# Attention stage of a perceiver block: weights of the next head group loaded at another point of SyncE's queue, GpSimd's key scale ahead of the pair sum, constant key rows written by DMA

## The chip, the cores and the metric

The kernel runs on one core of one Trainium2 chip. The metric is device time in microseconds (us) of one execution; lower is better. The kernel before took 886.54 us, the median of 3 runs (886.12 to 886.61). The execution that the profiler recorded took 888.15 us, of which its span is 886.4 us.

## The reference, cut to what matters

The input `x` (256 x 512) goes through cross attention to a context of 4096 tokens x 256, then a state space block, then a mixture of experts; each adds to `x`. Only the attention is touched:

```python
q = _ln((x @ Wq + bq).reshape(b, s1, H, HD), qn_w, qn_b)      # 16 heads of 32
kv = cat([y_main @ Wk + bk, y_main @ Wv + bv]).reshape(b, s2, H, 2 * HD)
k = _ln(kv[..., :HD], kn_w, kn_b)                             # each key of 32: (k - mean) * rstd * w + b
v = kv[..., HD:]
ctx = softmax(q @ k.T * SCALE) @ v                            # 256 queries, 4080 keys
```

The last 16 tokens of the context are keys of a second small attention, so the large one must mask them.

## The kernel before, in words

`attend` works on four groups of four heads (`NG` = 4, `G` = 4); head `h` of group `g` has the number n = 4g + h. There are 4096 keys in 8 blocks of 512 (`NB`), and a head takes 16 units of 256 keys (`UN`). Each engine has its own program; they meet at semaphores alone, and each engine and each DMA queue takes its instructions in the order written.

For a unit u of a head TensorE makes the scores (`scores`, L965) out of a stack of keys (`k_stack`, 99 rows: keys in a high part, a low part and the high part again, 96 rows, then three constant rows) and the queries (`q_group`, of which the last three rows carry minus the row maximum in three parts); ScalarE takes the exponential (L759) into one of six `probs` buffers; TensorE multiplies with the values (`weighted`, L978). For the sums of the softmax GpSimd adds the exponentials of two units (`probs_pair_sum`, L705, two buffers), and TensorE multiplies that by ones (`sums`, L988). TensorE does weighted and sums in batches at u = 5, 9, 13 and at u = 1 of the next head: pair sums 1 and 2 of a head are read at u = 9, 3 and 4 at u = 13, 5 and 6 at u = 1 of the next head, and 7 and then that head's own 0 at u = 5. A pair sum waits for the sum two before it, as there are two buffers. In the same units TensorE makes the scores of the next head once more for the row maxima (`max_unit`, L949), which VectorE reduces (L830); at u = 13 VectorE makes the maximum out of them and casts it into parts (`minus_max`, L835, L837, L839), at u = 14 TensorE turns it (`turn_max`, L955), and at u = 15 VectorE copies it into `q_group` (L844).

Beside group g the keys and values of group g + 1 are made, at fixed units t = 16h + u of the 64 in a group. Sixteen projections (`project`, L925) stand at t = 6, 8, 11, 14, ... 42, 46, and read `w_group` and, on VectorE, `b_group`, both loaded by `load_group_weights` (L88, L89). Each pair of projections is a block: ScalarE squares it one unit after its second projection, VectorE sums the squares two units after (L802), and GpSimd makes the reciprocal root three units after, in `key_scale`: an addition (L678) and a power (L681). Those third units are t = 11, 17, 22, 27, 33, 37, 42, 49 for blocks 0 to 7. VectorE multiplies the keys by it (`norm`, L807) at t = 21, 25, 29, 34, 38, 43, 47, 51, TensorE turns the block one unit later (L936), ScalarE and VectorE make the high and the low part (L734, L735, L814), and SyncE's queue copies them into a stack (`stack_high` L598, `stack_low` L603) in four chunks c.

GpSimd walks over units in pairs 2j, 2j + 1. For each pair it waits for the exponentials and makes the pair sum; then come the key scales whose unit lies in this pair. SyncE's queue in `group(g, more)` holds first the weights of group g + 1, then the stacks of heads 2 and 3, then the four chunks of head 0 of the next group, then the values and the stacks of its head 1. Group 0's keys are made ahead of all (a prologue), with all four bits of work following each other; there GpSimd writes the constant rows of both stacks after its eight key scales, with memsets (L691, L693, L695), and TensorE waits for them (`rows`, 8) before the first `turn_max`.

Of the kernel before, what the change touches and what calls it, by code (L numbers as in the profile page):

```python
# [20 lines left out]
QT = LQ // P  # L21
# [3 lines left out]
NDCA = 16  # L25
# [3 lines left out]
HD = 32  # L29
G = 4  # L30
NG = H // G
NB = 8
TB = LK // P // NB
BK = TB * P
KEYS = LK - NDCA
# [4 lines left out]
def two_part(t):  # L40

    return t.bitcast(F32)
# [44 lines left out]
def load_group_weights(sp, keep, w_scr, b_scr, g):  # L87
    sp.dma_start(two_part(keep.wg[:]), w_scr[:, :, :, bass.ts(g, 2 * P)]).then_inc(keep.wg_in, 16)  # L88
    sp.dma_start(keep.bg[:], b_scr[:, bass.ts(g, 2 * P)]).then_inc(keep.wg_in, 16)  # L89


def load_head_queries(sp, keep, q_scr, g, h):

    sp.dma_start(two_part(keep.qg[0:3 * HD, h, :]), q_scr[:, bass.ds(g * G + h, 1), :].rearrange("p h l -> p (h l)")).then_inc(keep.q_in[h], 16)


NO_KEY = -2.0 ** 99
# [389 lines left out]
def after_attention(keep):  # L487

    room = keep.vnew[:].rearrange("p t n -> p (t n)")
    wo = room[:, 0:MC * DM].rearrange("p (c n) -> p c n", c=MC)  # L490
    x = room[:, MC * DM + NG * LQ:].rearrange("p (t n) -> p t n", t=QT)
    return wo, room[:, MC * DM:MC * DM + NG * LQ], x


def attend(nc, io, keep, q_scr, w_scr, b_scr, d_scr):
# [5 lines left out]
    with ExitStack() as ctx:  # L501
        p = Pools(nc, ctx)
# [5 lines left out]
        kst = [p.sb(f"k_stack{i}", [3 * HD + 3, LK], F32R) for i in range(2)]  # L508
# [12 lines left out]
        mp = p.sb("minus_max_parts", [P, QT, 3], F32R)  # L521
# [3 lines left out]
        epst = p.sb("k_eps", [P, TB * G])  # L525
        krs = p.sb("k_rstd", [P, KS, TB * G])
        ones = p.sb("ones_hd", [P, HD])
        ps_e = [p.ps(f"ps_e{i}", [P, 2 * LQ]) for i in range(2)]
        ps_m = [p.ps(f"ps_m{i}", [P, BK]) for i in range(2)]
        ps_o = [p.ps(f"ps_o{i}", [P, 2 * LQ]) for i in range(2)]  # L530
# [3 lines left out]
        KVB, KTB = [ps_kv, ps_o[0]], [ps_kt, ps_o[1]]  # L534
        ring = [ps_kv, ps_kt]

        names = ("rows kv_ps kv_evac v_evac ksq_ready kss_ready kvar_pool kpow_ready kn_ready kt_ps kthi_ready "
                 "ktf_ready ktlo_ready ms_ready mx_ready nm_ready mp_hi mp_ready mt_ps qm_ready es_ready p_ready pv_ready "
                 "pair_ready sum_ready o_ready f_ready og_ready rden_ready cx_ready")
        s = {n: p.sem(n) for n in names.split()}  # L540
# [4 lines left out]
        UN = LK // P // 2  # L545
        MXU = QT * NB
        HV = 2 * NB
        NC4 = NB // 2
# [33 lines left out]
        def block_at(t, lag):  # L582

            done = [HALF_AT[2 * b + 1] + lag for b in range(NB)]
            return done.index(t) if t in done else None
# [7 lines left out]
        def stack_high(sp, h, c):  # L593

            ks = slice(c * 2 * BK, (c + 1) * 2 * BK)
            hr = slice(h * HD, (h + 1) * HD)
            for row in (0, 2 * HD):
                sp.dma_start(two_part(kst[h % 2][row:row + HD, ks]), two_part(kth[hr, ks])).then_inc(kst_in[h % 2][c], 16)  # L598

        def stack_low(sp, h, c):  # L600
            ks = slice(c * 2 * BK, (c + 1) * 2 * BK)
            hr = slice(h * HD, (h + 1) * HD)
            sp.dma_start(two_part(kst[h % 2][HD:2 * HD, ks]), two_part(ktl[hr, ks])).then_inc(kst_in[h % 2][c], 16)  # L603

        def stack(sp, h, c):
            stack_high(sp, h, c)
            stack_low(sp, h, c)
# [5 lines left out]
        @block.sync  # L613
        def _(sp):
            tiles = LK // P // NC4

            def copy_v(c):
                part = slice(c * tiles, (c + 1) * tiles)
                sp.dma_start(v[:, part, :], vnew[:, part, :]).then_inc(v_in[c], 16)

            def group(g, more):
                es = g * G * UN
                if more:
                    sp.wait_ge(s["kv_ps"], (g + 1) * HV)
                    load_group_weights(sp, keep, w_scr, b_scr, g + 1)
                for h in (2, 3):
                    for c in range(NC4):
                        sp.wait_ge(s["es_ready"], es + (h - 2) * UN + 4 * (c + 1))
                        stack(sp, h, c)
                    if more:  # L630
                        load_head_queries(sp, keep, q_scr, g + 1, h - 2)
                if more:
                    for c in range(NC4):

                        sp.wait_ge(s["es_ready"], es + 2 * UN + 4 * (c + 1))
                        sp.wait_ge(s["kthi_ready"], (g + 1) * NB + 2 * (c + 1))
                        stack_high(sp, 0, c)
                        sp.wait_ge(s["ktlo_ready"], (g + 1) * NB + 2 * (c + 1))
                        stack_low(sp, 0, c)
                    sp.wait_ge(s["es_ready"], es + 3 * UN)  # L640
                    load_head_queries(sp, keep, q_scr, g + 1, 2)
                    for c in range(NC4):
                        sp.wait_ge(s["pv_ready"], es + 3 * UN + 4 * (c + 1))
                        copy_v(c)
                        stack(sp, 1, c)
                    sp.wait_ge(s["es_ready"], es + 4 * UN)
                    load_head_queries(sp, keep, q_scr, g + 1, 3)

            for c in range(NC4):
                sp.wait_ge(s["kthi_ready"], 2 * (c + 1))  # L650
                stack_high(sp, 0, c)
                sp.wait_ge(s["ktlo_ready"], 2 * (c + 1))
                stack_low(sp, 0, c)
            for c in range(NC4):
                stack(sp, 1, c)
            group(0, True)
            for g in range(1, NG - 1):
                group(g, True)

            for c in range(NC4):  # L660
                sp.wait_ge(v_in[c], (NG - 1) * 16)
            wo, dca, x = after_attention(keep)
            sp.wait_ge(keep.d_out, 16)
            sp.dma_start(dca, d_scr).then_inc(keep.dca_in, 16)
            sp.dma_start(wo, io["L0_xattn_Wo"].rearrange("(c p) n -> p c n", p=P)).then_inc(keep.wo_in, 16)
            sp.dma_start(x, io["x"].rearrange("o (t p) d -> p (o t) d", p=P)).then_inc(keep.xb_in, 16)
            group(NG - 1, False)

        @block.gpsimd
        def _(pool):  # L670
            for n, (t, value) in enumerate(((epst[:], 1e-6), (mhalf[:], -0.5))):
                pool.memset(t, value).then_inc(s["kvar_pool"], 1)
                pool.wait_ge(s["kvar_pool"], n + 1)
            def key_scale(gp, b):

                at = gp * NB + b
                pool.wait_ge(s["kss_ready"], at + 1)
                pool.tensor_tensor(kv[:, b, :], kv[:, b, :], epst[:], ALU.add).then_inc(s["kvar_pool"], 1)  # L678
                pool.wait_ge(s["kvar_pool"], at + 3)
                wait(pool, "kn_ready", at - KS + 1)  # L680
                pool.tensor_tensor(krs[:, b % KS, :], kv[:, b, :], mhalf[:], ALU.pow).then_inc(s["kpow_ready"], 1)  # L681

            for b in range(NB):
                key_scale(0, b)
            pool.wait_ge(s["kpow_ready"], NB)
            pool.memset(ones[:], 1.0).then_inc(s["rows"], 1)
            pool.memset(two_part(mp[:, :, 0:1]), 1.0).then_inc(s["rows"], 1)

            for i in range(2):
                pool.wait_ge(s["rows"], 3 * i + 2)  # L690
                pool.memset(two_part(kst[i][3 * HD:, :]), 1.0).then_inc(s["rows"], 1)  # L691
                pool.wait_ge(s["rows"], 3 * i + 3)
                pool.memset(two_part(kst[i][3 * HD:3 * HD + 1, 0:KEYS]), 0.0).then_inc(s["rows"], 1)  # L693
                pool.wait_ge(s["rows"], 3 * i + 4)
                pool.memset(two_part(kst[i][3 * HD:3 * HD + 1, KEYS:]), NO_KEY).then_inc(s["rows"], 1)  # L695
            pool.wait_ge(s["rows"], 8)

            for n in range(NG * G):
                g, h = divmod(n, G)
                for j in range(UN // 2):  # L700

                    pair = n * UN // 2 + j
                    pool.wait_ge(s["p_ready"], n * UN + 2 * j + 2)
                    wait(pool, "sum_ready", pair - 1)
                    pool.tensor_tensor(prs[:, pair % 2, :], probs(n * UN + 2 * j), probs(n * UN + 2 * j + 1), ALU.add).then_inc(s["pair_ready"], 1)  # L705
                    for t in (h * UN + 2 * j, h * UN + 2 * j + 1):
                        if g + 1 < NG and block_at(t, 3) is not None:
                            key_scale(g + 1, block_at(t, 3))

        @block.scalar  # L710
        def _(act):
# [185 lines left out]
        def _(pe):  # L897
# [138 lines left out]
            for k in range(FIRST_MAX + MXU):  # L1036
# [3 lines left out]
                    turn(0, at(k, TURN), True)  # L1040
                if 0 <= k - FIRST_MAX < MXU:
                    max_unit(0, 0, 0, k - FIRST_MAX)
            pe.wait_ge(s["rows"], 8)
            turn_max(0)
            pe.wait_ge(s["kthi_ready"], NB)
            group(0, True)
# [1036 lines left out]
```

## Time and profile before

| | |
|---|---|
| median of 3 runs | 886.54 us |
| the profiled execution, its span | 888.15 us, 886.4 us |
| TensorE matmuls busy | 710.2 us, 80% |
| VectorE busy | 519.7 us, 59% |
| ScalarE busy | 363.3 us, 41% |
| GpSimd busy | 308.5 us, 35% |
| attention stage | some 77 to 553 us of the span |
| mean granted clock of TensorE | 0.899 of full speed |

Busy time of TensorE counts matmuls as they are shown, and one that runs at the lower clock counts longer. A gap in a row of TensorE stands in brackets at the end of its line, with the instruction that ended it. A DMA has two times: that of its issue on SyncE's queue (a row of SPq), and its landing, which shows only as the end of a wait. In the parts of the page that cut the span into 40 slices, a slice is 22.2 us.

### The profile page before, as it was taken

The numbers are of one execution on the slowest core, as the hardware profiler recorded it, in microseconds if no ns is written. First come the engines' busy times: TensorE is split into PE (matmuls) and PEld (weight loads), VectorE is DVE, ScalarE is ACT, GpSimd is POOL, SyncE is SP. The second block draws the span as 40 slices with busy tenths as digits, with TensorE's granted clock in tenths as the row PEclk, the third lists the DMA queues.
The fourth block names the chain that finished last, engine by engine and source line by source line (L and its number), as shares of the span: only waits on it lengthen the run. The fifth ranks groups of instructions, "written<-read, shape, count | busy, mean of one in ns | idle before, by whom it ended". The sixth has DMA issues, their size and how long they took to land. (4 is left out here: it accounts for less than half of the span.)

```text
span 886.4 us, 14122 instructions
## 1 busy us (share of the span) xinstructions
PE 710.2 (80%) x5129; PEld 539.8 (61%) x5129; DVE 519.7 (59%) x934; ACT 363.3 (41%) x678; POOL 308.5 (35%) x246
## 2 busy tenths in 40 slices
PE   2757848998789987799969997566969649999997
PEld 2446726775457764577735553356844538888886
DVE  3863676685537764477746750418583366666664
ACT  1341433565435653456635554105451123334330
POOL 2010883685546774356754555003010200000000
PEclk9976957998899997899979999768989669999999
DMA  9621053221352311632118510212650122433300
GB/s 309 234 72 43 18 113 95 60 59 36 102 158 65 71 37 54 187 76 58 42 27 241 152 28 1 40 47 71 205 157 1 15 72 89 130 103 98 98 1 24
DMA packets 47292, 77.32 MB, mean 87 GB/s; under 512 B 15024, under 2 KB 27328, under 8 KB 47008
## 3 DMA queue, kind: packets, MB, share of 16 engines
q1 hardware_dynamic: 45328, 73.78, 29.7%
q10 hardware_dynamic: 1904, 2.74, 0.9%
q8 instruction: 37, 0.61, 0.3%
q14 instruction: 23, 0.19, 0.1%
HBM read 39.80 MB, written 5.24 MB: 51 GB/s over the span
## 5 line engine op out<-in xcount | busy, mean ns | idle before, releaser
L705 POOL TENSOR_TENSOR probs_pair_sum<-probs 128x512 f32<-128x512 f32 x128 | 169.0, 1335 | 170.5 <-PE ps_o L988 165.5
L830 DVE TENSOR_REDUCE row_max<-ps_m 128x1 f32<-128x512 f32 (+1 forms) x256 | 168.4, 682 | 80.3 <-PE ps_m L949 79.1
L759 ACT ACTIVATE probs<-ps_e 128x512 f32<-128x512 f32 x256 | 148.2, 597 | 142.8 <-PE ps_e L965 140.0
L949 PE MATMUL ps_m<-k_stack,q_group 96*128 96x512 f32 (+1 forms) x256 | 117.0, 470 | 13.5 <-DVE row_max L830 8.9
L965 PE MATMUL ps_e<-q_group,k_stack 99*128 99x256 f32 x512 | 114.6, 308 | 13.6 <-DVE q_group L844 9.6
L965 PEld LDWEIGHTS ps_e<-q_group,k_stack 99*128 99x128 f32 x512 | 93.7, 200 | 44.0 <-issue 14.0
L681 POOL TENSOR_TENSOR k_rstd<-k_var,minus_half 128x16 f32<-128x16 f32 x32 | 93.9, 2933 | 2.5
L978 PE MATMUL ps_o<-probs,v 128*32 128x256 f32 x1024 | 82.0, 410 | 0.0
L949 PEld LDWEIGHTS ps_m<-k_stack,q_group 96*128 96x128 f32 x256 | 51.0, 205 | 46.0 <-DVE row_max L830 21.2
L925 PE MATMUL ps_kv<-w_group,ctx_T_hi 128*128 128x256 f32 x232 | 45.3, 300 | 11.5 <-DMA b_group<-b_scratch 8.9
L988 PE MATMUL ps_o<-probs_pair_sum,ones_hd 128*32 128x256 f32 x512 | 52.7, 395 | 0.8 <-POOL probs_pair_sum L705 0.8
L978 PEld LDWEIGHTS ps_o<-probs,v 128*32 128x32 f32 x1024 | 31.7, 115 | 25.8 <-issue 6.9
L925 PEld LDWEIGHTS ps_kv<-w_group,ctx_T_hi 128*128 128x128 f32 x232 | 37.5, 205 | 14.1 <-DMA b_group<-b_scratch 9.6
L925 PE MATMUL ps_kt<-w_group,ctx_T_hi 128*128 128x256 f32 x216 | 39.1, 283 | 0.0
L807 DVE TENSOR_TENSOR x<-k_centred,k_rstd 128x512 f32<-128x512 f32 x32 | 25.9, 811 | 16.2 <-POOL k_rstd L681 16.2
L1818 ACT ACTIVATE gate_T_hi<-ps_wt 128x352 fp32r<-128x352 f32 x32 | 13.3, 462 | 46.9 <-PE ps_wt L1800 46.6
L925 PEld LDWEIGHTS ps_kt<-w_group,ctx_T_hi 128*128 128x128 f32 x216 | 32.0, 190 | 0.3
L814 DVE TENSOR_TENSOR k_T_lo<-x,k_T_hi 128x512 fp32r<-128x512 f32 x32 | 23.8, 742 | 10.4 <-ACT k_T_hi L735 10.1
L988 PEld LDWEIGHTS ps_o<-probs_pair_sum,ones_hd 128*32 128x32 f32 x512 | 19.6, 115 | 15.5 <-issue 4.8
L797 DVE TENSOR_TENSOR k_centred<-ps_kv,b_group 128x256 f32<-128x256 f32 x29 | 12.3, 423 | 28.2 <-PE ps_kv L925 27.5
L1266 DVE TENSOR_TENSOR w_in_T_lo<-ps_wt,w_in_T_hi 128x512 fp32r<-128x512 f32 x18 | 12.4, 686 | 26.7 <-ACT w_in_T_hi L1215 26.7
L1825 DVE TENSOR_TENSOR gate_T_lo<-ps_wt,gate_T_hi 128x352 fp32r<-128x352 f32 x32 | 15.4, 518 | 21.4 <-ACT gate_T_hi L1818 21.3
(348 smaller groups left out, 1390.4 us busy)
## 6 DMA issues: line engine op xcount, KB each, us to landing
k_stack<-k_T_hi SPq DMA_DIRECT2D x128, 128.0 KB, 2.4
k_stack<-k_T_lo SPq DMA_DIRECT2D x64, 128.0 KB, 2.5
v<-v_new SPq DMA_DIRECT2D x12, 512.0 KB, 4.5
down_rows<-L_ffn_down_proj_w SPq DMA_DIRECT2D x8, 704.0 KB, 7.3
w_in_rows<-L_attn_W_in SPq DMA_DIRECT2D x18, 256.0 KB, 2.7
ctx_in<-ctx SPq DMA_DIRECT2D x8, 512.0 KB, 12.4
gate_rows<-L_ffn_gate_proj_w SPq DMA_DIRECT2D x8, 512.0 KB, 3.8
up_rows<-L_ffn_up_proj_w SPq DMA_DIRECT2D x8, 512.0 KB, 5.0
```

The source lines that it names most:

```text
L681: pool.tensor_tensor(krs[:, b % KS, :], kv[:, b, :], mhalf[:], ALU.pow).then_inc(s["kpow_ready"], 1)
L705: pool.tensor_tensor(prs[:, pair % 2, :], probs(n * UN + 2 * j), probs(n * UN + 2 * j + 1), ALU.add).then_inc(s["pair_ready"], 1)
L759: act.activation(probs(i), ps_e[u % 2][:], ACT.Exp).then_inc(s["p_ready"], 1)
L807: dve.tensor_tensor(kn.rearrange("p t (h d) -> p (t h) d", d=HD), kc[:, b % KR], bc(krs[:, b % KS, :], 2, HD), ALU.mult).then_inc(s["kn_re ...
L814: dve.tensor_tensor(ktl[:, ks], ktf, two_part(kth[:, ks]), ALU.subtract).then_inc(s["ktlo_ready"], 1)
L830: dve.reduce_max(mx[:, t, kb:kb + 1], ps_m[u % 2][:, 0:keys_in(kb)], AX.X).then_inc(s["mx_ready"], 1)
L925: last = pe.matmul(bank[:, t * 2 * P:(t + 1) * 2 * P], a[:, c, tok], wg[:, w, c, :], start=i == 0, stop=i == len(passes) - 1)
L949: pe.matmul(ps_m[u % 2][:, 0:m], qg[0:3 * HD, h, t * P:(t + 1) * P], kst[h % 2][0:3 * HD, kb * BK:kb * BK + m], start=True, stop=True).the ...
L965: last = pe.matmul(ps_e[u % 2][:, t * LQ:(t + 1) * LQ], kst[h % 2][:, ks:ks + P], qg[:, h, :], start=True, stop=True)
L978: last = pe.matmul(ps_o[h % 2][row:row + HD, 0:LQ], v[:, 2 * u + t, h * HD:(h + 1) * HD], pr[:, (n * UN + u) % PR, t, :], start=u < 2, sto ...
L988: last = pe.matmul(ps_o[h % 2][row:row + HD, LQ:], ones[:], prs[:, pair % 2, t * LQ:(t + 1) * LQ], start=False, stop=j >= UN // 2 - 2, ski ...
L1825: dve.tensor_tensor(lo, keep.ps_t[(j * NT + n) % 2][0:r, 0:w], two_part(hi), ALU.subtract).then_inc(keep.wt_lo, 1)
```

## The change

Three edits in `attend`:

1. `load_group_weights` of the next group leaves the head of `group`. Group 1's weights are loaded after the four stack chunks of head 0 in the prologue and before those of head 1. The weights of group g + 2 are loaded in `group(g)` just before the last chunk (c = 3) of the next group's head 0 stack, behind waits for all projections of group g + 1 (`kv_ps`) and for their evacuation by VectorE (`kv_evac`).
2. On GpSimd the key scales of a pair of units stand ahead of the pair sum of the same units.
3. The three constant rows of both stacks come by eight DMAs from small tiles, which GpSimd fills at the start of the stage before its first key scale; TensorE waits for `rows` 5 and `rows_in` 128.

```diff
+        zrow = p.sb("no_mask", [KEYS // 34, 34])
+        nrow = p.sb("masked", [1, NDCA])
             def group(g, more):
                 es = g * G * UN
-                if more:
-                    sp.wait_ge(s["kv_ps"], (g + 1) * HV)
-                    load_group_weights(sp, keep, w_scr, b_scr, g + 1)
...
                 if more:
                     for c in range(NC4):
 
+                        if c == NC4 - 1 and g + 2 < NG:
+                            sp.wait_ge(s["kv_ps"], (g + 2) * HV)
+                            sp.wait_ge(s["kv_evac"], (g + 2) * HV)
+                            load_group_weights(sp, keep, w_scr, b_scr, g + 2)
                         sp.wait_ge(s["es_ready"], es + 2 * UN + 4 * (c + 1))
                         sp.wait_ge(s["kthi_ready"], (g + 1) * NB + 2 * (c + 1))
                         stack_high(sp, 0, c)
...
+            sp.wait_ge(s["rows"], 5)
+            for i in range(2):
+                for row in (1, 2):
+                    sp.dma_start(two_part(kst[i][3 * HD + row:3 * HD + row + 1, :]), ones[:]).then_inc(s["rows_in"], 16)
+                sp.dma_start(two_part(kst[i][3 * HD:3 * HD + 1, 0:KEYS]), zrow[:]).then_inc(s["rows_in"], 16)
+                sp.dma_start(two_part(kst[i][3 * HD:3 * HD + 1, KEYS:]), nrow[:]).then_inc(s["rows_in"], 16)
             for c in range(NC4):
                 sp.wait_ge(s["kthi_ready"], 2 * (c + 1))
                 stack_high(sp, 0, c)
                 sp.wait_ge(s["ktlo_ready"], 2 * (c + 1))
                 stack_low(sp, 0, c)
+            sp.wait_ge(s["kv_ps"], HV)
+            sp.wait_ge(s["kv_evac"], HV)
+            load_group_weights(sp, keep, w_scr, b_scr, 1)
             for c in range(NC4):
                 stack(sp, 1, c)
...
+            pool.memset(ones[:], 1.0).then_inc(s["rows"], 1)
+            pool.memset(zrow[:], 0.0).then_inc(s["rows"], 1)
+            pool.memset(nrow[:], NO_KEY).then_inc(s["rows"], 1)
+            for t in range(QT):
+                pool.memset(two_part(mp[:, t, 0:1]), 1.0).then_inc(s["rows"], 1)
             for b in range(NB):
                 key_scale(0, b)
-            pool.wait_ge(s["kpow_ready"], NB)
-            pool.memset(ones[:], 1.0).then_inc(s["rows"], 1)
-            pool.memset(two_part(mp[:, :, 0:1]), 1.0).then_inc(s["rows"], 1)
-            for i in range(2):
-                pool.wait_ge(s["rows"], 3 * i + 2)
-                pool.memset(two_part(kst[i][3 * HD:, :]), 1.0).then_inc(s["rows"], 1)
...
                     pair = n * UN // 2 + j
+                    for t in (h * UN + 2 * j, h * UN + 2 * j + 1):
+                        if g + 1 < NG and block_at(t, 3) is not None:
+                            key_scale(g + 1, block_at(t, 3))
                     pool.wait_ge(s["p_ready"], n * UN + 2 * j + 2)
                     wait(pool, "sum_ready", pair - 1)
                     pool.tensor_tensor(prs[:, pair % 2, :], probs(n * UN + 2 * j), probs(n * UN + 2 * j + 1), ALU.add).then_inc(s["pair_ready"], 1)
-                    for t in (h * UN + 2 * j, h * UN + 2 * j + 1):
-                        if g + 1 < NG and block_at(t, 3) is not None:
-                            key_scale(g + 1, block_at(t, 3))
...
-            pe.wait_ge(s["rows"], 8)
+            pe.wait_ge(s["rows"], 5)
+            pe.wait_ge(s["rows_in"], 16 * 8)
```

## Rows read from the trace of the kernel before

**Rows 1.** Waits of TensorE, whole span: total us, times, longest us.

```profile
PE ps_kt L936 <- DVE x L807: 12.9, 4, 3.9
PE ps_kv L936 <- DVE x L807: 9.0, 6, 2.3
PE ps_kv L925 <- DMA b_group<-b_scratch: 8.9, 2, 5.1
```

**Rows 2.** Timeline at 120-136 us: start, length, instruction, count, [idle before <-what ended it].

```profile
130.93 3.53 DVE L837 CAST minus_max_parts<-minus_max 128x2 fp32r<-128x2 f32 x1
130.94 3.49 POOL L693 MEMSET k_stack<- 1x4080 f32 x1
134.80 0.58 PE L955 MATMUL ps_m<-ident,minus_max_parts 128*3 128x128 f32 x2 [4.82 <-DVE minus_max_parts L839]
```

**Rows 3.** Timeline at 181-211 us, VectorE's cast beside GpSimd.

```profile
183.14 1.56 POOL L705 TENSOR_TENSOR probs_pair_sum<-probs 128x512 f32<-128x512 f32 x1 [1.43 <-PE ps_o L988]
183.66 1.06 DVE L837 CAST minus_max_parts<-minus_max 128x2 fp32r<-128x2 f32 x1
210.22 0.17 DVE L837 CAST minus_max_parts<-minus_max 128x2 fp32r<-128x2 f32 x1
```

**Rows 4.** Timeline at 203-218 us, block 6 of group 1.

```profile
203.60 0.68 DVE L802 TENSOR_REDUCE k_var<-k_sq 128x16 f32<-128x512 f32 x1
203.05 3.02 POOL L705 TENSOR_TENSOR probs_pair_sum<-probs 128x512 f32<-128x512 f32 x2 [0.40 <-PE ps_o L988]
212.42 2.91 POOL L681 TENSOR_TENSOR k_rstd<-k_var,minus_half 128x16 f32<-128x16 f32 x1
215.36 1.75 DVE L807 TENSOR_TENSOR x<-k_centred,k_rstd 128x512 f32<-128x512 f32 x1 [1.27 <-POOL k_rstd L681]
217.16 1.11 PE L936 MATMUL ps_kv<-ident,x 128*128 128x128 f32 x4 [2.29 <-DVE x L807]
```

**Rows 5.** Timeline at 220-232 us, block 7 of group 1.

```profile
222.00 3.03 POOL L705 TENSOR_TENSOR probs_pair_sum<-probs 128x512 f32<-128x512 f32 x2 [5.45 <-PE ps_o L988]
228.23 0.69 DVE L807 TENSOR_TENSOR x<-k_centred,k_rstd 128x512 f32<-128x512 f32 x1 [3.73 <-POOL k_rstd L681]
228.98 1.11 PE L936 MATMUL ps_kt<-ident,x 128*128 128x128 f32 x4 [3.93 <-DVE x L807]
```

**Rows 6.** Timeline at 212-257 us: weights of group 2 and where they are waited for.

```profile
212.61 0.42 DVE L797 TENSOR_TENSOR k_centred<-ps_kt,b_group 128x256 f32<-128x256 f32 x1 [2.02 <-PE ps_kt L925]
232.57 1.14 SPq L598 DMA_DIRECT2D k_stack<-k_T_hi  x2
251.17 0.62 SPq L89 DMA_DIRECT2D b_group<-b_scratch  x1
256.64 0.74 PE L925 MATMUL ps_kv<-w_group,ctx_T_hi 128*128 128x256 f32 x2 [3.87 <-DMA b_group<-b_scratch]
```

**Rows 7.** Stretches: length, busy us (x) of PE, PEld, DVE, ACT, POOL, PEclk, DMA, GB/s.

```profile
217.16:224.00 6.84, 6.74 (x40) 4.31 (x40) 3.22 (x6) 3.02 (x5) 2.00 (x2) 0.60 0.00 0
228.98:236.00 7.02, 6.22 (x40) 3.78 (x40) 3.80 (x7) 3.97 (x7) 2.56 (x2) 0.73 0.17 37
256.64:262.00 5.36, 5.36 (x30) 5.23 (x31) 1.71 (x3) 1.42 (x3) 0.00 (x0) 0.68 0.17 38
331.75:338.00 6.25, 5.99 (x40) 3.86 (x40) 3.47 (x6) 3.07 (x6) 1.95 (x2) 0.73 0.00 0
342.95:352.00 9.05, 8.37 (x55) 5.19 (x59) 5.00 (x8) 4.55 (x8) 2.54 (x2) 0.67 0.20 45
...
214.00:232.00 18.00, 11.14 (x63) 6.97 (x67) 8.18 (x12) 6.12 (x11) 8.68 (x6) 0.64 0.04 8
```

**Rows 8.** Timeline at 161-170 us, block 1's key scale and the pair sums around it.

```profile
163.50 2.54 POOL L705 TENSOR_TENSOR probs_pair_sum<-probs 128x512 f32<-128x512 f32 x2 [1.17 <-PE ps_o L988]
168.38 0.39 PE L988 MATMUL ps_o<-probs_pair_sum,ones_hd 128*32 128x256 f32 x2
```

**Rows 9.** Wait of GpSimd, whole span: total us, times, longest us.

```profile
POOL probs_pair_sum L705 <- PE ps_o L988: 165.5, 60, 11.7
```

More of the change, by code:

```diff
@@ L535, in attend @@
         ring = [ps_kv, ps_kt]
-        names = ("rows kv_ps kv_evac v_evac ksq_ready kss_ready kvar_pool kpow_ready kn_ready kt_ps kthi_ready "
+        names = ("rows rows_in kv_ps kv_evac v_evac ksq_ready kss_ready kvar_pool kpow_ready kn_ready kt_ps kthi_ready "
                  "ktf_ready ktlo_ready ms_ready mx_ready nm_ready mp_hi mp_ready mt_ps qm_ready es_ready p_ready pv_ready "
@@ L681, in key_scale @@
                 pool.tensor_tensor(krs[:, b % KS, :], kv[:, b, :], mhalf[:], ALU.pow).then_inc(s["kpow_ready"], 1)
+            pool.memset(ones[:], 1.0).then_inc(s["rows"], 1)
[3 more added lines that the diff above has]
+                pool.memset(two_part(mp[:, t, 0:1]), 1.0).then_inc(s["rows"], 1)
             for b in range(NB):
                 key_scale(0, b)
-            pool.wait_ge(s["kpow_ready"], NB)
-            pool.memset(ones[:], 1.0).then_inc(s["rows"], 1)
-            pool.memset(two_part(mp[:, :, 0:1]), 1.0).then_inc(s["rows"], 1)
-            for i in range(2):
-                pool.wait_ge(s["rows"], 3 * i + 2)
-                pool.memset(two_part(kst[i][3 * HD:, :]), 1.0).then_inc(s["rows"], 1)
[L692 to L696, printed above, removed]
             for n in range(NG * G):
```

## The prediction

> **What bounds the kernel now.** I read the page's 40 slices first: TensorE is busy nine tenths or more in most slices of the attention stage, but three times per stage it falls to six or seven tenths together with its granted clock. So the stage ends with TensorE, and what can be won are its gaps and the slow stretches behind them. The waits of TensorE name the gaps [rows 1]: 21.9 us in 10 waits for VectorE's scaled keys (L807), 8.9 us in 2 waits for `b_group`. I then took every TensorE gap of over 0.7 us from the timeline between 134 and 553 us. Outside the row maxima's own (1.0 to 1.1 us at head ends) there are only four kinds, and the change has a part for each:
>
> - D, once: 4.82 us before the first turned maximum [rows 2].
> - A, once in each of groups 0, 1, 2: 2.29 us before block 6 is turned [rows 4]; 331.75 and 447.79 us repeat it.
> - B, once in each: 3.93, 3.92, 3.92 us before block 7 is turned [rows 5]; the repeats are at 342.95 and 459.00.
> - C, at the start of groups 1 and 2: 3.87 us [rows 6] and 5.08 us (372.62; 8.9 in all [rows 1]) for the weights.
>
> Behind A, B and C the granted clock is at its lower level, 1.2 GHz, for some us. In a stretch of length L with mean clock m, which TensorE fills, the time lost is L x (1 - m) [rows 7]. After A: 6.84 x 0.40 = 2.7, 6.25 x 0.27 = 1.7, and the third like the second, 1.7: 6.1 us. After B: 7.02 x 0.27 = 1.9, 9.05 x 0.33 = 3.0, third the same: 7.9 us. After C: 5.36 x 0.32 = 1.7 and for the other the same, with 5.38 us at 0.67: 3.5 us.
>
> **The constant rows (D).** Before, GpSimd's six memsets run from 120.1 to 134.6 us. TensorE's turn needs them and also VectorE's parts. VectorE's cast of 128x2 elements takes 3.53 us instead of 0.17 [rows 2, 3], and ends when the memset ends; the 1.06 us cast ends with GpSimd's pair sum too [rows 3]. So the memsets hold the path twice over, both until 134.6. Without them: maximum at 130.9, cast 0.17, subtraction 0.16 with its start, turn 0.12 later: 131.4 instead of 134.8, 3.4 us won. The eight DMAs replace them on SyncE's queue. The last weights and queries left it before 76 us, the first stack chunk comes at 101.8 us, and eight issues of 0.6 us (a chunk's two last 1.14, a weight's one 0.62 [rows 6]) are 5 us: nothing. Five tiny memsets of 0.1 us stand before the first key scale, for which GpSimd idled 9.3 us: nothing. If the small packets of these DMAs were to take even 10 us, TensorE asks for them 50 us later. Between 0 and 3.4 won, I take 3.4, since both holders are seen to end together.
>
> The Trainium skill's Advanced Engine Details and Errata (VectorE Performance Modes) says that VectorE's second SBUF port is shared with GpSimd and that GpSimd's instructions and VectorE's two-port ones block each other. The casts here agree: 3.53 and 1.06 us beside GpSimd, 0.17 us alone [rows 2, 3].
>
> **Group 1's weights, in the prologue.** Two issues, 1.25 us, now come before head 1's stack chunks instead of behind them. Head 1's first chunk is then issued at 126.5 to 128.4 and, with 2.4 us to landing (the page's median for these), is there at 131 (133 if the 640 KB of weights are in its way). TensorE wants it 1.8 us after the turn, at 133.2. Later chunks come every 1.9 us and are wanted from 136 on. Cost 0, at most 1 us. No gain either, as these weights were not waited for.
>
> **The weights of groups 2 and 3 (C).** They now leave when c = 3 is next. The last projection's evacuation is at 212.61 us, c = 2 leaves from 211.1 to 214.2, and c = 3 left only at 232.57 for want of block 7 [rows 6]. So the two issues fall into some 18 us in which the queue had nothing else and the 16 engines moved 8 GB/s (0.04 of their time [rows 7]). With the 5.5 us that `b_group` took from issue to its reader in the worst place (251.17 to 256.64 [rows 6]; there the engines were busy 0.86 of 236 to 256 us) they are in by 222, 30 us early. What waits behind the new wait: c = 3, which needs a block turned seven units later, so nothing. Both gaps go: 8.9 us. What is late next: nothing that I found; the projection bank was read a group earlier, and the values' copies issued from 236 us are past. With the gap the fall of the clock behind it goes, 3.5 us. C is worth 0 to 12.4; I take 12.4.
>
> **Key scale ahead of the pair sum (A and B).** Block 6's squares were summed at 203.60 us. GpSimd was free at 206.07 (203.05 + 3.02), then waited 4.8 us for a sum of TensorE, made the pair sum, and only then the power, 212.42 to 215.33 [rows 4]. Ahead of the pair sum it runs at 206.1 to 209.3, inside that wait. VectorE then scales right behind its copy into `q_group`, at 214.1 to 214.8, and TensorE, done at 214.9, has next to no gap: 2.25 x 3 = 6.7 us, and the 6.1 us of slow clock behind. That clock could fall for another gap: the 1.1 us one stays, but the other head ends show such gaps with the clock at full speed, so I take all of it.
>
> Block 7 (t = 49): now GpSimd makes pair sum 7 of the old head and pair sum 0 of the new one (222.00, 3.03 us for both), then the scale [rows 5]. After the change only the first, 1.5 us, stands ahead, since the one behind it shares the units with the scale. B shrinks by 1.5 us to 2.4: 4.5 us in three. It does not go. Does the clock still fall? After A's gap of 2.29 us it fell three times of three, after 1.1 us never: 0 to 7.9 us. I take a third, 2.6.
>
> The price: a pair sum of the same units comes 3.13 us later (0.22 + 2.91). At t = 22, 27, 42 and 11 it would have waited for TensorE anyway (GpSimd waits 165.5 us so [rows 9]): 0. At t = 37 I walked the order and found the second pair sum of two ready just when TensorE comes: 0, at most 0.5. At t = 17 it shows: pair sum 7 at 163.50 to 164.77, scale to 167.96, pair sum 0 to 169.2, and TensorE reads it at 168.38 [rows 8]: a new gap of 0.9. At t = 33 the same walk gives 0.9 too. At t = 49 B itself makes room. So 6 new gaps of 0.9: 5.4 us lost; between 0 (if the batch is late for other reasons) and 6 x 1.8, with pair sums of 1.5 us each as in rows 5 and a late summation. Such short gaps never moved the clock.
>
> **Sum.** D 3.4 + A 6.7 + 6.1 + B 4.5 + 2.6 + C 8.9 + 3.5 - 5.4 = 30.3 us. Against the profiled execution's own 888.15 (span 886.4 and 1.75 around it) that is 857.8; it lay 1.6 us over the median of the runs, so against the median 886.54 I forecast 856.2, say 856.
>
> **The rivals.**
>
> 1. The gaps go but others stay just long enough, and the clock still falls at A's or C's places. For it: B remains, and rows 7 show that a gap costs as much again in clock. Against it: after C's and A's gaps nothing else of over 1.2 us stands nearby. Then 6.1 + 3.5 + 2.6 are missing: 856 + 12 = 868.
> 2. The other way: B's clock holds throughout (+5.3) and the six new gaps don't appear (+5.4): 845. For it: TensorE's batch at u = 5 starts with 1 us of other work. Against: I counted that.
> 3. The weights are still late, because c = 3 waits or the transfer lands late: then 12.4 are missing, 868.5. Against it stand the 18 empty us.
> 4. GpSimd in flight blocks VectorE's cast. By rows 3 a cast waits for GpSimd's instruction to end. The power (2.91 us) now runs before u = 13, where the cast is: in group 0 from 153.6 to 156.8 us with the cast at 156.07, in the second heads until 183.0 with the cast at 183.66, in the third until 209.3 with the cast at 210.22. Nine casts are within 1 us of being caught for up to 2.9 us; TensorE comes for the result 1.7 us after it, so 1.2 us each, 10.8 in all: 867. The skill's sentence on the shared port speaks for this one; no row shows a cast beside a power.
> 5. Slower: the delayed pair sums set TensorE's pace. The mechanism is the queue of pair sum, scale, pair sum (1.3 + 3.1 + 1.3 us) between two batches some 6 to 7 us apart; from 196 to 206 us GpSimd is already busy 9.53 of 10 us. 24 scales delay a pair sum by 3.13 us each; if nothing hides it, that is 75 us, and with 35.7 won elsewhere (30.3 + 5.4) the time is 886.5 + 75 - 36 = 926. It decides from 35.7 / 24 = 1.5 us of mean delay on; I read 0.9 at six and 0 at eighteen.
> 6. The edits don't reach the path: A, B and C are ended by something right behind what is shown. Then about 886. Against it: each row names one releaser, and the moved work's inputs are seen ready 3 to 20 us before.
>
> **Chances.** Forecast (850 to 862) 0.60, rival 1 0.10, rival 2 0.12, rival 3 0.06, rival 4 0.05, rival 5 0.04, rival 6 0.03. Low end of the range: rival 2's 845. High end: 868, from rivals 1, 3 and 4. Outside lie rivals 5 and 6, and half of those whose centre is at an end: 0.2. A change of under 0.2% (1.8 us) could not be told from none. Faster 0.93, same 0.03, slower 0.04.
>
> **What would show it.** D: the first turned maximum follows the maximum by 0.7 us, and the cast there lasts 0.17 us. A: no gap before block 6's turn, and the granted clock stays full until the third head's end. B: gaps of 2.4 us before block 7's turn. C: no wait for `b_group`, its issue some 3 us after the last evacuation. The price: six waits of L988 for L705 of about 0.9 us at the fifth units of the second and third heads. I am wrong if such waits add up to over 12 us, if casts (L837) last 2 us or more, or if the time is outside 845 to 868.

## The result, and the profile after

The changed kernel took 874.58 us, the median of 4 runs (871.28 to 877.54), against 886.58 us for the kernel before on the same chips: a ratio of 0.9844, with a 95% interval from 0.9813 to 0.9875. It is faster by 12 us, and not by the 30 that were forecast; it lies above the range, which ended at 868. The profiled execution took 877.54 us, with a span of 875.8.

Of the waits of TensorE in the changed kernel, whole span (total us, times, longest us), these five answer to [rows 1]:

```profile
PE ps_kt L941 <- DVE x L812: 12.2, 4, 3.7
PE ps_e L970 <- DVE q_group L849: 10.5, 16, 1.4
PE ps_m L960 <- DVE minus_max_parts L844: 5.4, 6, 1.5
PE ps_o L993 <- POOL probs_pair_sum L713: 3.0, 7, 1.0
PE ps_kv L941 <- DVE x L812: 2.1, 3, 0.7
```

`b_group` is gone from the list, and so are two thirds of the waits into `ps_kv` (9.0 us in 6 before, 2.1 in 3 now). But the waits into `ps_kt`, which hold gap B, are 12.2 us where they were 12.9, and two are new or longer: for the row maximum's parts (once 4.8 before, now six times) and for the pair sum (0.8 us once before, 3.0 in 7 now, of which 1.0 stands where the 0.8 stood, at the end of the stage).

To see where the time went I took the start of each turned maximum (L955 before, L960 after) out of the timelines. The stretch between two of them is about one head. In us, before and after, with the weights alone beside them (first experiment):

| stretch | before | after | weights alone |
|---|---|---|---|
| first projection to first turned maximum | 57.6 | 53.9 | 57.5 |
| first heads, groups 0, 1, 2 | 23.4, 28.2, 29.4 | 22.8, 23.6, 23.6 | 23.3, 22.5, 22.5 |
| second heads | 27.0, 27.5, 27.5 | 28.7, 30.7, 29.3 | 27.0, 27.5, 27.5 |
| third heads | 27.3, 27.3, 27.3 | 28.3, 28.3, 28.3 | 27.3, 27.3, 27.3 |
| fourth heads | 31.7, 31.8, 31.8 | 28.7, 28.1, 28.1 | 31.6, 31.8, 31.9 |
| heads of group 3 | 18.2, 18.3, 18.2 | 18.2, 18.2, 18.2 | 18.2, 18.3, 18.1 |

So the prologue gave 3.7 us, the first heads 11.1, the fourth heads 10.5, and the second and third heads took back 6.8 and 3.0. That is 15.5 us. The profiled spans differ by 10.6 only. The stage began 2.1 us later (first projection at 79.27 us instead of 77.22), and the part behind the last turned maximum took 359.7 us instead of 356.9. No edit touches the code of either part. Over the twelve profiled executions of this study the first projection lay between 75.8 and 79.7 us, and the part behind the last turned maximum took 352.7 to 360.8. The start is chance: the same changed kernel began at 76.74 us in its second profile. For the part behind it is not settled: the changed kernel took 359.7 and 359.0 us there, the weights alone 354.1, and weights with rows 354.4, so it may be chance or may go with the kernel. Nor are start and prologue quite independent: the two profiles that began latest (79.27 and 79.65) have the shortest prologues, 53.9 and 54.2 us, and the seven others with the new rows 54.6 to 55.0. So the rows are worth 2.5 to 3.3 us in the prologue, and 3.7 in this one profile.

### The profile page after: what moved, and what is told of

It reads as the page before. It is cut to its first block and busy times, and to the rows that moved or that the text cites. A ratio compares the mean times of both kernels' runs of the same rounds, so it can differ in the third digit from the quotient of the medians.

```text
span 875.8 us, 14128 instructions
## 1 busy us (share of the span) xinstructions
PE 714.5 (82%) x5129; PEld 541.3 (62%) x5129; DVE 525.4 (60%) x934; ACT 363.1 (41%) x678; POOL 295.4 (34%) x243
## 5 line engine op out<-in xcount | busy, mean ns | idle before, releaser
L713 POOL TENSOR_TENSOR probs_pair_sum<-probs 128x512 f32<-128x512 f32 x128 | 166.6, 1318 | 167.0 <-PE ps_o L993 150.5
L970 PE MATMUL ps_e<-q_group,k_stack 99*128 99x256 f32 x512 | 114.3, 308 | 14.5 <-DVE q_group L849 10.5
L812 DVE TENSOR_TENSOR x<-k_centred,k_rstd 128x512 f32<-128x512 f32 x32 | 28.5, 890 | 8.7 <-POOL k_rstd L693 8.6
L993 PEld LDWEIGHTS ps_o<-probs_pair_sum,ones_hd 128*32 128x32 f32 x512 | 18.8, 114 | 19.9 <-POOL probs_pair_sum L713 7.2
L819 DVE TENSOR_TENSOR k_T_lo<-x,k_T_hi 128x512 fp32r<-128x512 f32 x32 | 24.6, 769 | 10.3 <-ACT k_T_hi L740 10.1
L1272 DVE TENSOR_TENSOR w_in_T_lo<-ps_wt,w_in_T_hi 128x512 fp32r<-128x512 f32 x18 | 12.4, 688 | 26.0 <-ACT w_in_T_hi L1221 26.0
L1824 ACT ACTIVATE up_T_hi<-ps_wt 128x352 fp32r<-128x352 f32 x32 | 13.2, 461 | 30.0 <-PE ps_wt L1806 29.9
```

Source lines behind the costliest of these rows:

```text
L812: dve.tensor_tensor(kn.rearrange("p t (h d) -> p (t h) d", d=HD), kc[:, b % KR], bc(krs[:, b % KS, :], 2, HD), ALU.mult).then_inc(s["kn_re ...
L970: last = pe.matmul(ps_e[u % 2][:, t * LQ:(t + 1) * LQ], kst[h % 2][:, ks:ks + P], qg[:, h, :], start=True, stop=True)
L993: last = pe.matmul(ps_o[h % 2][row:row + HD, LQ:], ones[:], prs[:, pair % 2, t * LQ:(t + 1) * LQ], start=False, stop=j >= UN // 2 - 2, ski ...
L1824: act.activation(hi, keep.ps_t[(j * NT + n) % 2][0:r, 0:w], ACT.Copy).then_inc(keep.wt_hi, 1)
```

## The experiments

**The weights alone.** The kernel before with only the loads moved.

```diff
-                if more:
-                    sp.wait_ge(s["kv_ps"], (g + 1) * HV)
-                    load_group_weights(sp, keep, w_scr, b_scr, g + 1)
...
+                        if c == NC4 - 1 and g + 2 < NG:
+                            sp.wait_ge(s["kv_ps"], (g + 2) * HV)
+                            sp.wait_ge(s["kv_evac"], (g + 2) * HV)
+                            load_group_weights(sp, keep, w_scr, b_scr, g + 2)
...
+            sp.wait_ge(s["kv_ps"], HV)
+            sp.wait_ge(s["kv_evac"], HV)
+            load_group_weights(sp, keep, w_scr, b_scr, 1)
```

> The kernel before with the earlier loads of the weights alone. Theory L (each part acts where it stands, and GpSimd's part eats its own gain): both waits for b_group (3.9 and 5.1 us) and the slow clock behind them go, some 12.4 us, so about 874 against 886.5. Rival R (the clock or another wait takes back what any part wins, and that is why the three together fell short): 6 us or less, 880 or more.

Measured: 872.69 us (871.18 to 878.10, 6 runs) against 887.49, ratio 0.9839 (0.9809 to 0.9869). The part alone gives as much as all three together. Its first heads of groups 1 and 2 last 22.5 us instead of 28.2 and 29.4, 12.6 us in all where 12.4 were forecast. SyncE's queue in this kernel (start, length, instruction):

```profile
210.68 1.14 SPq L598 DMA_DIRECT2D k_stack<-k_T_hi  x2
213.25 0.51 SPq L603 DMA_DIRECT2D k_stack<-k_T_lo  x1
213.85 0.58 SPq L88 DMA_DIRECT2D w_group<-w_scratch  x1
214.47 0.64 SPq L89 DMA_DIRECT2D b_group<-b_scratch  x1
```

The weights leave right behind chunk c = 2, at 214 us instead of 250.5 to 251.2 [rows 6], and nothing stands in their way.

**The key scale alone.** The kernel before with the loop of key scales put ahead of the pair sum, all eight blocks.

> The kernel before with the key scale ahead of the pair sum alone. Theory L: 10 to 11 us won before and behind block 6, about 1 at block 7, and as much lost again: pair sums late at the sixth unit of the second and third heads (some 0.9 to 1.1 us each, six times) and the row maximum's parts late at unit 15 of the first and second heads (0.9 to 1.0 each, five or six times). So within 3 us of the kernel before: 884 to 889. Rival R: this part wins its 14 us in full when it is alone, 873.

Measured: 889.11 us (884.97 to 891.43, 12 runs) against 887.49, ratio 1.0014 (0.9992 to 1.0035). This part is worth nothing. Its fourth heads last 28.7, 28.1 and 27.1 us (31.8 before), its second and third ones 28.7 to 29.3 and 28.3: what it wins at block 6 it loses elsewhere.

**The constant rows alone.** The kernel before with the eight DMAs in place of the memsets.

> The kernel before with the constant rows by DMA alone. Theory L: 3.6 us won between the first projection and the first turned maximum, 883. Rival: the stage's start, 2 us later in the profile of the changed kernel, comes from this part (five memsets and eight DMAs at its start), so 885.

Measured: 885.29 us (881.45 to 889.05, 12 runs) against 887.49, ratio 0.9965 (0.9945 to 0.9984). In its profile the first projection is at 76.24 us, so the late start is not this part's. The time is the rival's 885 and not the 883 of the theory, though the rival's reason is out: the prologue is 2.6 us shorter (54.9 instead of 57.5), and the part behind the last turned maximum is long here (360.5 us). The timeline ahead of the first turned maximum answers to [rows 2]:

```profile
130.39 0.17 DVE L836 TENSOR_REDUCE minus_max<-row_max 128x2 f32<-128x16 f32 x1
130.59 0.17 DVE L838 CAST minus_max_parts<-minus_max 128x2 fp32r<-128x2 f32 x1
130.80 0.16 DVE L840 TENSOR_TENSOR minus_max_parts<-minus_max,minus_max_parts 128x2 fp32r<-128x2 f32 x1
131.10 0.58 PE L956 MATMUL ps_m<-ident,minus_max_parts 128*3 128x128 f32 x2 [1.46 <-DVE minus_max_parts L840]
```

The cast lasts 0.17 us instead of 3.53, and the turn follows the maximum by 0.7 us instead of 4.1.

**Block 7's pair sum held back.** The changed kernel; GpSimd waits ahead of pair sum 0 of the fourth heads until VectorE has scaled block 7.

```diff
+                    if g + 1 < NG and h == 3 and j == 0:
+                        pool.wait_ge(s["kn_ready"], (g + 2) * NB)
                     pool.wait_ge(s["p_ready"], n * UN + 2 * j + 2)
```

> The changed kernel with one more wait on GpSimd: at the start of the fourth heads the pair sum behind block 7's key scale waits until VectorE has scaled block 7, so that the two don't run at once. Theory L (the scaling of block 7 takes 1.74 us instead of 0.68 because GpSimd's pair sum runs beside it): 0.68 us, TensorE's gap before block 7 shrinks from 3.75 to 2.7, 3 us less in three groups, 871 to 872. Rival (the scaling is slow for another reason): it stays at 1.7 and the gap at 3.7, 874 to 875.

Measured: 870.22 us (866.60 to 876.07, 6 runs), ratio 0.9813 (0.9785 to 0.9840). The timeline around block 7 in the changed kernel:

```profile
220.03 1.28 POOL L713 TENSOR_TENSOR probs_pair_sum<-probs 128x512 f32<-128x512 f32 x1 [6.06 <-PE ps_o L993]
220.95 0.91 DVE L819 TENSOR_TENSOR k_T_lo<-x,k_T_hi 128x512 fp32r<-128x512 f32 x1
221.27 0.67 POOL L690 TENSOR_TENSOR k_var<-k_var,k_eps 128x16 f32<-128x16 f32 x1
222.02 2.91 POOL L693 TENSOR_TENSOR k_rstd<-k_var,minus_half 128x16 f32<-128x16 f32 x1
224.90 1.26 POOL L713 TENSOR_TENSOR probs_pair_sum<-probs 128x512 f32<-128x512 f32 x1
224.96 1.74 DVE L812 TENSOR_TENSOR x<-k_centred,k_rstd 128x512 f32<-128x512 f32 x1 [2.50 <-POOL k_rstd L693]
226.76 1.11 PE L941 MATMUL ps_kt<-ident,x 128*128 128x128 f32 x4 [3.74 <-DVE x L812]
```

and in this experiment:

```profile
220.21 2.91 POOL L693 TENSOR_TENSOR k_rstd<-k_var,minus_half 128x16 f32<-128x16 f32 x1
223.15 0.69 DVE L814 TENSOR_TENSOR x<-k_centred,k_rstd 128x512 f32<-128x512 f32 x1 [2.50 <-POOL k_rstd L693]
223.90 1.11 PE L943 MATMUL ps_kt<-ident,x 128*128 128x128 f32 x4 [2.69 <-DVE x L814]
223.92 1.27 POOL L715 TENSOR_TENSOR probs_pair_sum<-probs 128x512 f32<-128x512 f32 x1 [0.81 <-DVE x L814]
```

Without the pair sum beside it VectorE's scaling lasts 0.69 us instead of 1.74, and the gap is 2.69 instead of 3.74. That the collision made the missing 1.05 us is shown. The fourth heads gained less than that in this execution (28.0, 28.0, 28.0 against 28.7, 28.1, 28.1): in groups 1 and 2 the clock was at its lower level after block 6 as well, which it was not in the changed kernel's first profile, and that cost some 1.6 us each.

**The changed kernel again.** No edit.

> The changed kernel once more, beside its variants on one chip: 874.6 again, within 2 us. If the start of the stage (2 us late in its first profile, with the work ahead of it at the lower clock) was chance, the first projection is near 76.5 us and not at 79.3.

Measured: 876.61 us (875.69 to 879.50, 6 runs) against 889.01, ratio 0.9878 (0.9839 to 0.9917). First projection at 76.74 us: the late start was chance. The heads agree with its first profile to 0.2 us, except 27.1 in one fourth head (28.1) and 30.8 instead of 29.3 in one second head; the prologue took 54.8 us instead of 53.9.

**Weights and rows, without the scale.** The changed kernel with the key scales behind the pair sum.

> The changed kernel with the key scale behind the pair sum again, as before. Theory L: the scale's part is worth nothing (its own run gave 0.14% slower), so this is no slower than the changed kernel: 887.5 - 14 - 3 = 870 to 872. Rival (the parts help each other: with the weights early, the scale's order is worth its gain): 880 or more.

Measured: 870.75 us (869.17 to 872.93, 6 runs), ratio 0.9808 (0.9770 to 0.9846), 5.9 us less than the changed kernel beside it. Its heads are those of the weights alone. In the profiles the stretch from the first projection to the last turned maximum is 2.3 us shorter than in the changed kernel's (436.3 against 438.6), and the part behind it 4.6 us shorter (354.4 against 359.0), in code that is the same. So the second part doesn't help the others either, and the change is better without it by 2.3 us; why the rest differs stays open.

**Only blocks 6 and 7 ahead.**

```diff
-                        if g + 1 < NG and block_at(t, 3) is not None:
+                        if g + 1 < NG and block_at(t, 3) in (6, 7):
                             key_scale(g + 1, block_at(t, 3))
...
+                        if g + 1 < NG and block_at(t, 3) is not None and block_at(t, 3) not in (6, 7):
+                            key_scale(g + 1, block_at(t, 3))
```

> The changed kernel with the key scales of blocks 0 to 5 behind the pair sum again, and only those of 6 and 7 ahead. Theory L (the loss comes from the scales that nobody waits for: late pair sums in blocks 1 and 4, and pair sums 5 and 6 back to back beside the row maximum's parts in blocks 0 and 3): the second and third heads fall back to 27.0 to 27.5 and 27.3 us, the first to that of the weights alone (22.5), 10 us less than the changed kernel, 863 to 865. Rival (the loss belongs to blocks 6 and 7): 872 or more.

Measured: 866.66 us (865.00 to 868.20, 6 runs), ratio 0.9758 (0.9720 to 0.9797), 10 us less than the changed kernel beside it. First heads 22.6, 22.5, 22.5, second 27.0, 27.5, 27.5, third 27.3, fourth 27.4, 28.6, 28.6 us: all that the second part lost is back, and what it won stays. The level is 2 us over the expected one, with a start at 79.65 us in its profile.

**Block 7 one pair sum earlier.** As the run before (the loop behind the pair sum is that run's), but block 7's scale stands ahead of the pair sum of units 46 and 47.

```diff
+                    if g + 1 < NG and h == 2 and j == UN // 2 - 1:
+                        key_scale(g + 1, 7)
                     for t in (h * UN + 2 * j, h * UN + 2 * j + 1):
-                        if g + 1 < NG and block_at(t, 3) is not None:
+                        if g + 1 < NG and block_at(t, 3) in (6,):
                             key_scale(g + 1, block_at(t, 3))
```

> As the run before, but block 7's scale stands one pair sum earlier still, ahead of the pair sum of units 46 and 47, for which GpSimd waits on TensorE anyway. Theory L (TensorE's gap before block 7 is the chain batch, pair sum, scale, VectorE): GpSimd starts the scale when the squares are summed, some 3 us before that batch ends, the gap of 3.7 goes entirely, and in most groups the slow clock behind it: 11 us for the gaps and 0 to 8 for the clock under the run before, 846 to 854. Rival (the gap is VectorE's or ScalarE's order around unit 51): no less than 862.

Measured: 852.94 us (850.70 to 855.88, 6 runs) against 889.01, ratio 0.9599 (0.9562 to 0.9636). It beats both kernels. The timeline around block 7:

```profile
213.31 0.22 POOL L690 TENSOR_TENSOR k_var<-k_var,k_eps 128x16 f32<-128x16 f32 x1 [3.19 <-DVE k_var L812]
213.61 2.92 POOL L693 TENSOR_TENSOR k_rstd<-k_var,minus_half 128x16 f32<-128x16 f32 x1
215.15 0.89 PE L998 MATMUL ps_o<-probs_pair_sum,ones_hd 128*32 128x256 f32 x8
216.49 2.95 POOL L715 TENSOR_TENSOR probs_pair_sum<-probs 128x512 f32<-128x512 f32 x2
218.84 1.15 DVE L817 TENSOR_TENSOR x<-k_centred,k_rstd 128x512 f32<-128x512 f32 x1
220.05 1.11 PE L946 MATMUL ps_kt<-ident,x 128*128 128x128 f32 x4 [0.39 <-DVE x L817]
```

The scale starts when the squares are summed (213.31) and runs while TensorE makes the batch that GpSimd would wait for. It ends at 216.53, 2.3 us before VectorE wants it. The gap is 0.39 us here, 0.98 in groups 1 and 2. The fourth heads last 26.8, 24.4 and 24.1 us, 9.3 us less than in the run before; its profiled execution was the slowest of the six. No long gap stands before block 6 or 7 any more, but the clock still fell behind the shorter ones, for longest in group 0 (columns as in [rows 7]):

```profile
213.00:216.00 3.00, 3.00 (x28) 1.24 (x26) 0.83 (x2) 1.94 (x3) 2.61 (x2) 0.55 0.62 199
220.50:225.00 4.50, 4.50 (x32) 2.33 (x31) 1.39 (x3) 1.94 (x3) 1.33 (x2) 0.50 0.06 14
424.00:428.00 4.00, 3.76 (x31) 2.30 (x31) 2.07 (x4) 2.29 (x4) 1.95 (x2) 0.58 0.00 0
```

In group 1 it fell only later, at 328 us.

**Blocks 1 and 4 behind, the rest ahead.** One run.

> The changed kernel with the scales of blocks 1 and 4 alone behind the pair sum again. Read from the turned maxima, that is per head: if these two make pair sum 0 late for the batch at u = 5, the third heads fall from 28.3 to 27.3 us, the second ones from 28.7 to 27.8 (their other 0.9 is not touched), and the first heads stay at 23.6. Rival (blocks 0 and 3 do it all): 28.3 and 28.7 stay.

Measured: 871.42 us against 889.94 beside it. First heads 23.6 in groups 1 and 2, second 27.9 in group 0, third 27.7 us. The second heads of groups 1 and 2 missed the expected 27.8: they took 29.9 (30.7 and 29.3 in the changed kernel), with the clock at its lower level for some 3 us in each. So these two blocks cost 0.9 in the second heads, read from group 0, and 0.6 in the third. Of the 1.0 us there, 0.45 remains, and with blocks 6 and 7 alone ahead it is gone: that leaves block 5 (t = 37), the only other one moved whose pair sums are read in this stretch at once. Its share follows from the difference and was not run by itself.

**Blocks 0 and 3 behind, the rest ahead.** One run.

> The changed kernel with the scales of blocks 0 and 3 alone behind the pair sum again. If their moving is what sets two pair sums back to back beside the cast and the subtraction of the row maximum's parts, the subtraction takes 0.17 us again instead of 1.18, the first heads of groups 1 and 2 fall from 23.6 to 22.5, the second heads from 28.7 to 27.8, and the third heads stay at 28.3. Rival: 23.6 stays, and the subtraction with it.

Measured: 872.37 us against 889.94. First heads 22.5 in groups 1 and 2, second 27.9 in group 0, third 28.3 us, as expected. The timeline of the changed kernel at the end of the second head of group 0:

```profile
178.89 2.91 POOL L693 TENSOR_TENSOR k_rstd<-k_var,minus_half 128x16 f32<-128x16 f32 x1
181.83 2.79 POOL L713 TENSOR_TENSOR probs_pair_sum<-probs 128x512 f32<-128x512 f32 x2
182.37 1.06 DVE L842 CAST minus_max_parts<-minus_max 128x2 fp32r<-128x2 f32 x1
183.47 1.18 DVE L844 TENSOR_TENSOR minus_max_parts<-minus_max,minus_max_parts 128x2 fp32r<-128x2 f32 x1
184.70 0.38 PE L960 MATMUL ps_m<-ident,minus_max_parts 128*3 128x128 f32 x2 [0.71 <-DVE minus_max_parts L844]
```

Before, the scale of block 3 stood between pair sums 5 and 6, and VectorE's subtraction (0.16 us) ran beside it freely. Now two pair sums run back to back. The cast waits for the first to end, as it did before [rows 3], and the subtraction then for the second. In this experiment the subtraction (here L847) takes at most 166 ns in all sixteen heads, against 1190 ns in the run before it:

```profile
L847 DVE TENSOR_TENSOR minus_max_parts<-minus_max,minus_max_parts x16: 162/164/166, 131.0 to 509.5; 128x2 fp32r<-128x2 f32 x16
```

## Why the prediction was wrong, point by point

**D held.** 3.4 us forecast. From the maximum to its turn it is just that, 4.1 us before and 0.7 after, for the reason given: the cast fell from 3.53 to 0.17 us. The whole prologue gained 3.7 in this profile and 2.5 to 3.3 in the eight others.

**C held.** 12.4 forecast, 12.6 measured. With all three parts in, 1.5 us of it was spent again on the parts of the row maximum.

**A held by half.** The gap before block 6's turn is gone, and nothing but 0.3 us more before the head's first scores replaced it (1.11 to 1.41), as the low part (L819) ran beside a pair sum. The forecast that the clock then stays up was right in groups 1 and 2 of the first profile and wrong in group 0: from 216 to 220 us the changed kernel granted 0.57, which by the prediction's own rule lost 4 x 0.43 = 1.7 us. The kernel's second profile shows the same in group 0. The stretches of the changed kernel (length, busy us of PE, PEld, DVE, ACT, POOL, PEclk, DMA, GB/s), answering to [rows 7]:

```profile
213.00:216.00 3.00, 1.59 (x11) 1.05 (x9) 2.63 (x5) 1.82 (x4) 0.97 (x1) 1.00 0.42 93
216.00:220.00 4.00, 4.00 (x32) 1.96 (x31) 1.69 (x3) 2.10 (x4) 0.00 (x0) 0.57 0.58 178
264.00:268.00 4.00, 2.09 (x14) 1.61 (x14) 3.56 (x7) 1.99 (x4) 1.14 (x1) 0.95 0.23 52
268.00:272.00 4.00, 4.00 (x33) 3.20 (x36) 1.94 (x4) 0.98 (x2) 0.00 (x0) 0.62 0.29 71
336.45:345.45 9.00, 8.47 (x55) 5.24 (x59) 4.96 (x8) 4.51 (x8) 2.54 (x2) 0.65 0.20 44
```

**B failed, and it was the step with the largest error.** The prediction said that the gap shrinks from 3.9 to 2.4 us, because one pair sum less stands ahead of the scale. The order was as described, and GpSimd finished the scale 1.3 us earlier relative to the start of its pair sum (4.90 us behind 220.03 instead of 6.20 behind 222.00 [rows 5]): one pair sum less is worth 1.75, and 0.45 of it was lost as its addition ran beside VectorE's low part. What the prediction left out is what the moved pair sum then does. It starts as the power ends, which is the moment at which VectorE starts the scaling that TensorE waits for, and the two slow each other: 1.74 us instead of 0.69. Of 1.5 us promised 0.2 arrived, and the clock behind it fell in every group as before (9.00 x 0.35 = 3.2 us in group 1). The row that would have told it stood in front of me: the scaling of block 6 took 1.75 us beside a pair sum [rows 4]. I used that row for its end and never asked why it was long. The 7.1 us taken for B (4.5 and 2.6) were nearly all wrong; the fourth heads gave 10.5 us where A and B together were to give 19.9. Of these 9.4 us, 3.9 are B's gaps (3 x 1.3), 2.6 the clock behind them, 1.7 the clock behind A in group 0 and 0.9 the longer gap before the head's first scores.

**The price was right where it was walked through, and incomplete.** The wait for pair sum 0 at the sixth unit was forecast at 0.9 us in the second and third heads. In the second heads the batch, from its first sum to the next scores, takes 2.32 us (165.30 to 167.62) instead of 1.43 (167.48 to 168.91), so 0.9 more, and in the third 2.44, so 1.0. The wait rows show only 0.3 to 0.4 each, and not the six of 0.9 that the prediction named as its sign, since TensorE starts the batch before it comes to the late pair sum. Three things were missing:

- Block 5, for which "0, at most 0.5" was said; it costs about 0.45 in each group once block 4 is back in its place. With both moved the third heads lose 1.0, so the two don't add up to more than that.
- The row maximum's parts: 1.0 us in the second heads of all groups and in the first heads of groups 1 and 2, 5 us. Rival 4 named the place and the engine, but with the wrong GpSimd instruction. It feared the power, and the changed kernel has such a cast beside a power in group 0:

```profile
151.71 2.91 POOL L693 TENSOR_TENSOR k_rstd<-k_var,minus_half 128x16 f32<-128x16 f32 x1
153.90 0.17 DVE L842 CAST minus_max_parts<-minus_max 128x2 fp32r<-128x2 f32 x1
```

  The power let it pass; the pair sums, put back to back by the move, caught the subtraction.
- "Such short gaps never moved the clock" was true of the kernel before and did not carry over. In group 1 gaps of 0.89 and 1.03 us within 3 us were followed by the clock at 0.62 from 268 to 272 us, and the second head took 30.7 us instead of 29.3; in group 2 the same two gaps were followed by the full clock. The pair stands at the end of the first heads of groups 1 and 2 in five of the profiles, and the clock fell behind it in five of these ten cases. Where the gap of 1.03 us stands alone, as before, it fell in none of fourteen.

In sum: 9.4 us missing in the fourth heads, 4.1 more than forecast lost in the second heads, 0.3 in the third and 1.5 in the first, 2.1 from the late start and 2.8 behind the last turned maximum, less 0.3 for D: 19.9, which within rounding is the distance (19.7) between 30.3 and the 10.6 us by which the profiled spans differ. The start is chance, as its second profile shows; the 2.8 us behind the last turned maximum stay open.

The whole second part, forecast at 14.5 us won (6.7 + 6.1 + 4.5 + 2.6 - 5.4), is worth nothing (ratio 1.0014 alone). The rivals: none was this case as written. Rival 1 had a part of it (the clock), rival 4 another. Rival 3 and rival 6 are excluded by the weights alone, rival 5 by the second and third heads, which lost 1.0 to 3.2 us each and not 3 per block.

## What to carry to other kernels

An order swap on an engine moves two instructions: ask of the one that moves back whom it now runs beside, as closely as of the one that moves ahead. Move only the instructions that somebody waits for; here six of eight scales had time to spare, and moving them cost all that the two others won (876.6 against 866.7 us). Here the late value was best started inside a wait that the engine had anyway, which gave another 14 us in the medians. A row that is twice as long as its like is a finding: look for what ran beside it before using its length.

## What the runs showed of the hardware that was not expected

VectorE's 128x512 scaling out of two SBUF operands takes 0.68 to 0.70 us, also beside GpSimd's power, but 1.74 beside its pair sum (1.54 at 166.02 us in the changed kernel). In the kernel before:

```profile
166.30 2.92 POOL L681 TENSOR_TENSOR k_rstd<-k_var,minus_half 128x16 f32<-128x16 f32 x1
168.20 0.68 DVE L807 TENSOR_TENSOR x<-k_centred,k_rstd 128x512 f32<-128x512 f32 x1
```

The Trainium skill's GPSIMD Engine Reference (Key points) says that GpSimd shares its SBUF interfaces with VectorE and contends with VectorE instructions that have two SBUF inputs. For the pair sum the traces agree, 1.74 against 0.69 us. For the power, which reads 16 columns in 2.9 us, they show no loss.

A VectorE instruction of two columns can last until the GpSimd instruction in flight ends: 3.53 us beside a memset that writes one partition, 1.06 and 1.18 beside pair sums. It does not beside the power (0.17 at 153.90 us) nor beside the addition of 16 columns (0.16 at 184.76 us before). The next such instruction lasts as long again if a second pair sum follows at once.

The clock's fall is not a fixed price of a gap. After the gap of 1.4 us before the fourth head's first scores it came in group 0 of the changed kernel's first profile and not in groups 1 and 2; with block 7's pair sum held back it came there as well, for gaps of the same length. Whether it comes in a given execution stays open.
